# Half-chunk casts in the opening, interleaved casts and another order of spills and loads in an adaLN, attention and FFN kernel

## The edit

The opening loads w2's first chunk ahead of w1's, and w1's first chunk in two halves of columns, each with its own semaphore and its own ScalarE cast; TensorE's first four products wait for the half that they use. ScalarE's casts of s and of group 0's cond are interleaved. TensorE's first eight y products of group 0 go by row chunk q instead of by output chunk c. SyncE issues the spill of the last chunk of group 0 ahead of the second regroup, and the load of group 1's x1 behind the last regroup of group 0.

```diff
--- before.py
+++ after.py
@@ -177,7 +177,8 @@
         down_in, ffn_in, up_in = sem("down_in"), sem("ffn_in"), sem("up_in")
         ones_ok, ones_r_ok, zeros_ok, emb_ok = sem("ones_ok"), sem("ones_r_ok"), sem("zeros_ok"), sem("emb_ok")
         w1_hi_ok, w1_lo_ok, w2_hi_ok, w2_lo_ok = sem("w1_hi_ok"), sem("w1_lo_ok"), sem("w2_hi_ok"), sem("w2_lo_ok")
-        w2_hi0_ok = sem("w2_hi0_ok")
+        w2_hi0_ok, w1_half_ok = sem("w2_hi0_ok"), sem("w1_half_ok")
+        w1_half_in = [sem(f"w1_half_in{v}") for v in range(2)]
         mlp_mm, mlp_gelu = sem("mlp_mm"), sem("mlp_gelu")
         soft, att_exp_ok, att_mm, att_rows_ok = sem("soft"), sem("att_exp_ok"), sem("att_mm"), sem("att_rows_ok")
         agg_step, bias_ok = sem("agg_step"), sem("bias_ok")
@@ -202,6 +203,9 @@
 
         block = ctx.enter_context(nc.Block())
 
+        def half(v):
+            return slice(v * L // 2, (v + 1) * L // 2)
+
         def wait_w2_hi(engine, d):
 
             if d:
@@ -246,7 +250,9 @@
                     sp.wait_ge(out_ok, g * Q + c + 1)
                     sp.dma_start(out[g, c], x1[:, g, c, :]).then_inc(out_stored, 16)
 
-            load_w(0)
+            sp.dma_start(w2_raw[:, 0, :], attn_w2t[0]).then_inc(w2_in[0], 16)
+            for v in range(2):
+                sp.dma_start(w1_raw[:, 0, half(v)], attn_w1[0][:, half(v)]).then_inc(w1_half_in[v], 16)
             sp.dma_start(small_sb[:, :], small).then_inc(small_in, 16)
             load_w(1)
             sp.dma_start(const_sb[:, :], const).then_inc(const_in, 16)
@@ -267,7 +273,6 @@
             sp.wait_ge(w2_hi_ok, Q - 1)
             sp.wait_ge(w2_lo_ok, Q)
             sp.dma_start(ffn_raw[:, :, :], ffn_w).then_inc(ffn_in, 16)
-            load_x1(1)
 
             spill(0, 0)
             spill(0, 1)
@@ -275,11 +280,12 @@
             sp.wait_ge(edge_zero, 2)
             regroup(0, 0)
             spill(0, 2)
+            spill(0, 3)
             regroup(0, 1)
-            spill(0, 3)
             regroup(0, 2)
             regroup(0, 3)
 
+            load_x1(1)
             sp.wait_ge(cond_mm, 2 * Q)
             sp.dma_start(wq_sb, wq).then_inc(wq_in, 16)
             sp.wait_ge(down_hi_ok, Q)
@@ -380,7 +386,13 @@
 
             act.wait_ge(ones_ok, 1)
             load_table(ACT.Gelu, 0)
-            hi_of_w1(0)
+            for v in range(2):
+                act.wait_ge(w1_half_in[v], 16)
+                done = nc.scalar.copy(w1_hi[:, 0, half(v)], w1_raw[:, 0, half(v)])
+                if v:
+                    done.then_inc(w1_hi_ok, 1)
+                else:
+                    done.then_inc(w1_half_ok, 1)
             hi_of_w1(1)
             act.wait_ge(small_in, 16)
             act.wait_ge(mlp_mm, 1)
@@ -395,10 +407,14 @@
                 hi_of_w1(d)
                 hi_of_w2(d)
             load_table(ACT.Gelu, 2)
-            for q in range(Q):
-                hi_of_s(q)
-            for q in range(Q):
-                hi_of_cond(0, q)
+            hi_of_s(0)
+            hi_of_s(1)
+            hi_of_cond(0, 0)
+            hi_of_s(2)
+            hi_of_cond(0, 1)
+            hi_of_s(3)
+            hi_of_cond(0, 2)
+            hi_of_cond(0, 3)
             act.wait_ge(conv_in, 32)
             for v in range(2):
                 nc.scalar.copy(conv_hi[:, v, :], conv_raw[:, v, :]).then_inc(conv_hi_ok, 1)
@@ -452,6 +468,8 @@
         @block.vector
         def _(dve):
             def lo_of_w(d):
+                if d == 0:
+                    dve.wait_ge(w1_half_ok, 1)
                 dve.wait_ge(w1_hi_ok, d + 1)
                 nc.vector.tensor_tensor(w1_lo[:, d, :], w1_raw[:, d, :], w1_hi[:, d, :].bitcast(F32), ALU.subtract).then_inc(w1_lo_ok, 1)
                 wait_w2_hi(dve, d)
@@ -838,9 +856,12 @@
 
             pe.wait_ge(ones_ok, 1)
             keep_warm(8)
-            pe.wait_ge(w1_hi_ok, 1)
             wait_w2_hi(pe, 0)
             for q in range(Q):
+                if q < 2:
+                    pe.wait_ge(w1_half_ok, 1)
+                else:
+                    pe.wait_ge(w1_hi_ok, 1)
                 s_kind(w1_hi, w2_hi, 0, q)
             pe.wait_ge(w1_lo_ok, 1)
             for q in range(Q):
@@ -899,12 +920,12 @@
             pe.wait_ge(ctx_step, 1)
             cond(0)
             pe.wait_ge(s_masked, Q)
+            for q in range(Q):
+                pe.wait_ge(s_hi_ok, q + 1)
+                pe.wait_ge(cond_hi, q + 1)
+                for c in CHUNKS[0:2]:
+                    y_terms(c, q, s_hi, cond_hi_sb, first=q == 0)
             for n, c in enumerate(CHUNKS[0:2]):
-                for q in range(Q):
-                    if n == 0:
-                        pe.wait_ge(s_hi_ok, q + 1)
-                        pe.wait_ge(cond_hi, q + 1)
-                    y_terms(c, q, s_hi, cond_hi_sb, first=q == 0)
                 for q in range(Q):
                     if n == 0:
                         pe.wait_ge(s_lo_ok, q + 1)
```

## The computation

```python
h   = gelu(gelu(cond @ W0 + b0) @ W1 + b1)
att = softmax(h @ W2 + b2)                       # 8 kernels, one mixture per batch
c   = einsum('boi,bih->boh', einsum('bk,koi->boi', att, weight), x) + (att @ bias_k)[:, :, None]
s   = einsum('ds,td->st', w1, w2) * sparse_mask  # 512 x 512
x   = x + gelu(einsum('bds,st->bdt', c, s) + b2)
z   = grouped_conv1d(x, 9 taps, 4 groups) + (cond @ c_weight.T + bias)[:, :, None]
base   = einsum('bsi,oi->bso', z, W_org)
coeffs = softmax((z.mean(1) @ Wq.T) @ keys.T / sqrt(128))
out = x + base + einsum('be,bser,ero->bso', coeffs, einsum('bsi,eir->bser', z, down), up)
```

## Where the time went without the edit

| | |
|---|---|
| median of 3 runs | 133.06 us (132.69 to 133.19) |
| the profiled execution's own time | 133.21 us |
| its span | 131.4 us |
| TensorE busy, share of the span | 127.2 us, 97% |
| VectorE busy | 89.8 us, 68% |
| ScalarE busy | 52.3 us, 40% |
| granted TensorE clock, mean | 1.0 of full speed |
| TensorE idle before line 777, group 0 (first convolution matmul) | 0.57 us, ended by ScalarE's cast on line 361 |
| VectorE idle before the transposes on line 529, both groups | 3.0 us in 2 waits, the longest 2.7 us |
| first matmul of line 800 (h of group 0) on the chain | starts at 55.84 us |

### Profiler output for the unedited kernel

The page is one execution under the profiler, slowest core; times in us unless marked ns, Lnnn a source line. Parts: engine busy times, 40 slices in busy tenths (PEclk is TensorE's granted clock), DMA queues, the critical chain, the costliest instruction groups (busy, mean ns, idle before and its releaser), DMA issues.

```text
span 131.4 us, 1653 instructions
## 1 busy us (share of the span) xinstructions
PE 127.2 (97%) x624; PEld 105.3 (80%) x624; DVE 89.8 (68%) x144; ACT 52.3 (40%) x89; POOL 0.5 (0%) x6
## 2 busy tenths in 40 slices
PE   6999999999999899999999999999999999999992
PEld 6877889688898578888788887888887888898891
DVE  4558999979989999999487996599911019402231
ACT  4279309988656483590635900150001007000000
POOL 1000000000000000000000000000000000000000
PEclk9999999999999999999999999999999999999999
DMA  4999999986697757003993000000260000000232
GB/s 138 314 375 336 404 413 397 417 367 150 174 255 201 230 210 160 0 0 81 255 218 85 0 0 0 0 0 0 74 250 0 0 0 0 0 0 5 83 143 94
DMA packets 14424, 19.14 MB, mean 146 GB/s; under 512 B 9137, under 2 KB 9809, under 8 KB 13521
## 3 DMA queue, kind: packets, MB, share of 16 engines
q1 hardware_dynamic: 14416, 19.04, 45.4%
HBM read 14.84 MB, written 4.19 MB: 145 GB/s over the span
## 4 chain that ended last, share of the span: by engine, by line
PE 85%; DMA 6%; DVE 4%; ACT 2%; issue 1%; POOL 0%; DVEq 0%; ACTq 0%; POOLq 0%
PE bank L719 13%; PE bank L721 13%; PE bank L720 13%; PE bank L715 10%; PE bank L800 6%; PE bank L801 6%; PE bank L806 6%; PE bank L740 5%; DMA spilled<-x 4%; PE bank L712 3%; PE bank L736 3%; DMA x_sb<-spilled 2%; PE bank L777 2%; DVE x L496 2%; PE bank L778 1%; PE bank L782 1%
## 5 line engine op out<-in xcount | busy, mean ns | idle before, releaser
L719 PE MATMUL bank<-z_hi_sb,ffn_hi 128*128 128x512 f32 (+1 forms) x36 | 13.4, 371 | 0.0
L721 PE MATMUL bank<-z_lo_sb,ffn_hi 128*128 128x512 f32 (+1 forms) x36 | 13.2, 367 | 0.0
L720 PE MATMUL bank<-s_hi,cond_lo_sb 128*128 128x512 f32 (+1 forms) x36 | 13.2, 366 | 0.0
L719 PE MATMUL bank<-s_hi,cond_hi_sb 128*128 128x512 f32 (+1 forms) x36 | 13.2, 366 | 0.0
L720 PE MATMUL bank<-z_hi_sb,ffn_lo 128*128 128x512 f32 (+1 forms) x36 | 13.2, 366 | 0.0
L721 PE MATMUL bank<-s_lo,cond_hi_sb 128*128 128x512 f32 (+1 forms) x36 | 13.2, 365 | 0.0
L800 PE MATMUL bank<-z_hi_sb,down_hi 128*128 128x512 f32 x32 | 12.8, 400 | 0.0
L572 DVE TENSOR_TENSOR x<-bank,x 128x512 f32<-128x512 f32 x7 | 4.6, 687 | 11.7 <-PE bank L721 11.5
L801 PE MATMUL bank<-z_hi_sb,down_lo 128*128 128x512 f32 x32 | 12.5, 390 | 0.0
L367 ACT CAST z_hi_sb<-mask_sb 128x512 fp32r<-128x512 f32 x8 | 5.0, 621 | 13.8 <-DVE mask_sb L529 13.8
L529 DVE STREAM_TRANSPOSE mask_sb<-bank 128x512 f32<-128x512 f32 x8 | 7.9, 1067 | 3.0 <-PE bank L787 3.0
(11 more groups left out here) (128 smaller groups left out, 252.9 us busy)
## 6 DMA issues: line engine op xcount, KB each, us to landing
x_sb<-in_x SPq DMA_DIRECT2D x8, 256.0 KB, 7.2
x<-in_x_t SPq DMA_DIRECT2D x2, 1024.0 KB, 10.8
spilled<-x SPq DMA_DIRECT2D x8, 256.0 KB, 3.3
x_sb<-spilled SPq DMA_DIRECT2D x8, 256.0 KB, 5.1
out<-x SPq DMA_DIRECT2D x7, 256.0 KB, 2.3
w_raw<-in_attn_w SPq DMA_DIRECT2D x4, 256.0 KB, 4.3
w_raw<-in_attn_w2t SPq DMA_DIRECT2D x4, 256.0 KB, 4.5
mask_sb<-in_mask SPq DMA_DIRECT2D x2, 512.0 KB, 7.0
```

Source lines behind the costliest of these rows:

```text
L719: pe.matmul(dst, lhs_hi, rhs_hi, start=first, stop=False)
L720: pe.matmul(dst, lhs_lo, rhs_hi, start=False, stop=False)
L721: return pe.matmul(dst, lhs_hi, rhs_lo, start=False, stop=last)
```

## Expected

TensorE was taken to bound the kernel nearly everywhere, with the spill order deciding. Minus 0.1 us in the opening plus 0.3 at line 800 gave 133.2 us, no change; range 132.3 to 134.0 us.

## Measured

Change in run time: +0.52%.

| | before | after |
|---|---|---|
| median | 133.07 us (16 runs) | 133.63 us (16 runs) |
| lowest to highest | 132.43 to 133.77 us | 133.13 to 134.56 us |
| profiled execution, its span | 133.21, 131.4 us | 133.25, 131.5 us |
| TensorE idle before the first convolution matmul of group 0 | 0.57 us | 1.15 us |
| last spill of group 0, issue to landing | 4.70 us | 2.87 us |

The ratio is 1.0052, 95% interval 1.0032 to 1.0072: the change makes the kernel slower, by 0.56 us in the medians (0.69 us by the ratio). Ratios and intervals here come from runs in the fast state alone; the medians of the kernel with SyncE's two moves alone and of the kernel before that ran beside it hold one slow run each. The profiled execution of the kernel after is one of its faster ones (133.25 us), so the two spans differ by 0.1 us only.

A forecast was written before the change was run, and what follows sets the result against it.

The forecast's parts named there:

- The opening gives 0 to 0.2 us: Start of the kernel: warm-up matmuls hold TensorE until about 4.77 us, so earlier weights gain only 0 to 0.2 us.
- The interleaved casts put TensorE 0.9 us ahead, of which 0.2 us reaches the last spill: Group 0's y products: both chunks use each cast, TensorE 0.9 us ahead; ScalarE's own work lets about 0.2 us through.
- The edge load lands 1.1 us late: Edge load of group 0, issued after the last spill and sharing its queues: lands near 40.8 us instead of 39.72.
- From the edge copy to the last cast of z VectorE has no gap, and 0.8 us of slack absorb most of the delay: VectorE almost gapless up to 54.71 us; slack of 0.8 us against 1.1 late leaves TensorE 0.3 us late at line 800.
- the forecast's 0.5: End of VectorE's work on z: the last cast ends 0.5 us before TensorE's line 800 at 55.84 us.
- The main rows land sooner: Last regroup of group 0: the earlier last spill lets its main rows land sooner, while the edge chain ends later; no size given.
- the forecast 0.3 us at the h matmul: TensorE's line 800: 1.1 us of delay minus 0.8 of slack makes TensorE some 0.3 us late.
- The deferred 1 MB load is harmless: Load of group 1's x1, moved behind the last regroup: should still land before its residual near 49 us.
- No change, 133.2 us: Whole kernel: minus 0.1 us in the opening plus 0.3 at line 800 gives 133.2 us; chance of same 0.50.
- the likeliest case: Whole kernel: same time as before, 133.2 us, chance 0.50, against 0.23 for faster and 0.27 for slower.
- the 0.1 us credited to the opening: Start of the kernel: the sum took minus 0.1 us for the earlier weights.

## Looking back

### Why the edge rows decided, and which step of the sum failed

The kernel became 0.56 us slower (133.07 to 133.63 us). The cause is one transfer: the edge rows of the second regroup of group 0 are issued behind the last spill instead of ahead of it. In the changed kernel, putting only those edge rows back ahead of the spill gave 132.67 us; putting only the main rows of the same regroup ahead gave 134.06. That is 1.39 us from nothing but which of two transfers of about 250 KB goes first. With the moves of the spill and of the 1 MB load both undone, the rest of the change took 132.55 us; these two moves alone, made in the kernel before, took 133.96, where the kernel before beside both took 133.19.

One profile of each kernel shows how. Times are in us from the mixture start (the first matmul of group 0's `cond`) to the start of each event, with TensorE's wait in brackets. From the first h matmul to the end of the span all eight take 75.7 to 75.8 us. Beside the experiments the kernel before took 133.19 to 133.28 us.

| kernel | edge copy (VectorE) | first convolution matmul | first h matmul | median |
|---|---|---|---|---|
| before | 20.51 | 26.01 (0.57) | 36.47 | 133.07 |
| after | 21.48 | 26.55 (1.15) | 36.93 | 133.63 |
| after, load of x1 early again | 21.67 | 26.85 (1.28) | 37.32 | 133.55 |
| after, whole regroup ahead of the spill | 19.85 | 25.46 (0.82) | 35.88 | 132.70 |
| after, both moves undone | 19.79 | 25.24 (0.63) | 35.64 | 132.55 |
| before, with the two moves alone | 21.71 | 25.82 (0.20) | 37.03 (0.62) | 133.96 |
| after, edge rows alone ahead | 19.91 | 25.31 (0.67) | 35.69 | 132.67 |
| after, main rows alone ahead | 21.65 | 25.39 (none) | 36.97 (0.59) | 134.06 |

Two ways lead to the first h matmul. On one, the edge rows land, VectorE starts the edge copy, and its work up to the last z cast takes 15.26 us without a wait. On the other, the last regroup lands, ScalarE rounds its main rows, and TensorE runs from the convolution to the h matmul in about 10.4 us. With the edge rows behind the spill, the first way alone puts the h matmul near 36.8 us or later, whatever the main rows do. In the changed kernel both ways end within 0.14 us of each other: its wait of 1.15 us for the main rows sets the h matmul at 36.93, and without it the last z cast, 0.19 us ahead, would set it at about 36.79 (where TensorE does wait for that cast, it starts 0.05 us behind it). So the run with the main rows ahead removed that wait and gained nothing: 36.97. Why its median is still 0.43 us above the changed kernel's, this stage does not show; it stays open.

- **The opening gives 0 to 0.2 us.** Not seen, though no run had the new opening alone. The whole first chunk of w1 was rounded from 3.25 us on before; now its second half is rounded only from 4.58 on, and VectorE's remainder waits for it. In the six profiles with the new opening that second half was rounded from 4.58 to 5.30 us on and the mixture started at 18.85 to 19.57; in the two with the old one it started at 18.59 and 19.21.
- **The interleaved casts put TensorE 0.9 us ahead, of which 0.2 us reaches the last spill.** Right in kind, too small. Eight products in 2.11 us replaced four in 1.93 us. From the mixture start to the issue of the last spill it took 17.43 us before (36.64 - 19.21) and 17.06 after (35.91 - 18.85): 0.37 us. With both moves undone the h matmul came 0.83 us sooner than before (36.47 to 35.64).
- **The edge load lands 1.1 us late.** Right. Counted from the mixture start, it was issued 1.98 us later and the edge copy began 0.97 us later (39.72 - 19.21 = 20.51, 40.33 - 18.85 = 21.48). The Trainium skill, "DMA: Bandwidth & Descriptors", section "Queues, rings and completion order", says that each DMA engine takes one issuer's descriptors in ring order, though a later one may finish its write first. In this trace the order held: the spill landed at 38.79 us, the edge copy behind it started at 40.33.
- **From the edge copy to the last cast of z VectorE has no gap, and 0.8 us of slack absorb most of the delay.** The gapless stretch is right: 15.26 us, without the 0.29 us wait for the convolution. The slack was 0.64 us: 0.29 and, between the last z cast and the h matmul, 0.35 (55.33 to 55.68); the forecast's 0.5 took 55.84, where the chain enters that line, for the matmul's start. So 0.97 - 0.64 leaves 0.33 us, as forecast, with some luck: delay and slack were both taken too large by about 0.15. This compares two kernels that differ in everything. The two moves by themselves cost more: 1.29 us of the stage (35.64 to 36.93) and 1.08 in the medians (133.63 - 132.55), 0.93 for the spill's order alone (133.63 - 132.70).
- **The main rows land sooner.** Wrong, and this is the step that failed. The last spill took 2.87 us instead of 4.70, but the regroup behind it took 5.82 instead of 3.08, so its rows were cast 25.79 us after the mixture start instead of 25.25. Edge rows and two sets of main rows now stand in the queue before it. With the 1 MB load out of the way it still took 5.60 us, so the load is not the reason. The size is not fixed: with the two moves made in the kernel before, the same order took 4.7 us and the rows were cast 0.20 us sooner than before. In the changed kernel the wait for them turned the forecast 0.3 us at the h matmul into 0.46 (36.47 to 36.93).
- **The deferred 1 MB load is harmless.** Right: with it put back alone the kernel took 133.55 us, against 133.63.
- **No change, 133.2 us.** The range held the time, but the likeliest case was 0.4 us too low, and the measured difference lies outside its noise. Of the 0.56 us, 0.46 arise between mixture start and h matmul in the profiles, about 0.3 from the edge rows and 0.14 from the main rows, which were expected sooner; the 0.1 us credited to the opening did not show. The last 0.1 us is within the noise.

### What to carry to other kernels

When transfers share one issue queue, look at how much serial work hangs on each, and not only at which lands last: 248 KB of edge rows with 15 us of gapless VectorE work behind them were worth more than a last spill that landed 1.8 us faster. A wait in a profile is not the price of removing it: here 1.15 us of waiting hid a second way only 0.14 us shorter, and removing the wait alone gained nothing. A forecast against the kernel before mixes all parts of a change; what one part costs is read against the kernel that has all the others. A regroup of two transfers can be split, and the half that matters moved alone.

### What the runs showed of the hardware

The first four large products of the opening took 1.86 us in the profiled kernel before and 1.19 us in the run that changed only SyncE's later orders, though the opening is the same in both:

```profile
4.62 1.86 PE L715 MATMUL bank<-w_hi 128*128 128x512 f32 x4
```

```profile
4.68 1.19 PE L715 MATMUL bank<-w_hi 128*128 128x512 f32 x4
```

The Trainium skill, "TensorE: Matmul & The Clock Gate", Part 1, says that the number of slow first matmuls differs between runs of one kernel; these rows agree: four of these products start ahead of the rise in the first run and one in the second.

The mixture started 0.62 us apart in these two profiles (19.21 and 18.59 us). So two single profiles of one opening can differ by more than the change under study, and here this hid the loss in the spans (131.4 and 131.5 us; in the changed kernel's profile the record begins at 4.50 us, the earliest of all eight): stages are compared from a common event behind the opening.
